# Cross attention with 32 array rows per head, without masked copies of the queries

**Profile.** The page is one execution under the profiler, slowest core; times in us unless marked ns, Lnnn a source line. Parts: engine busy times, 40 slices in busy tenths (PEclk is TensorE's granted clock), DMA queues, the critical chain, the costliest instruction groups (busy, mean ns, idle before and its releaser), DMA issues. The chain is left out here.

```text
span 1191.9 us, 28654 instructions
## 1 busy us (share of the span) xinstructions
PE 1064.8 (89%) x8018; PEld 594.3 (50%) x8018; DVE 935.3 (78%) x2146; ACT 640.5 (54%) x1405; POOL 663.8 (56%) x1223
## 2 busy tenths in 40 slices
PE   2988888874998999999999999999979999999984
PEld 1455444443444545544544544544435566566653
DVE  4888888973777877878878878878848889889882
ACT  1677777751666766766767767766741122212211
POOL 2777777746665676676666666666201342432342
PEclk9999999986999999999999999999989999999998
DMA  2111111211223121111121121111130011011101
GB/s 71 40 58 53 53 53 53 62 55 38 82 74 93 52 55 49 51 56 48 52 56 47 52 56 48 51 53 43 33 98 18 18 36 54 18 54 54 36 18 35
DMA packets 78916, 60.27 MB, mean 51 GB/s; under 512 B 14736, under 2 KB 77584, under 8 KB 78864
## 3 DMA queue, kind: packets, MB, share of 16 engines
q1 hardware_dynamic: 78864, 59.63, 17.2%
HBM read 34.15 MB, written 12.58 MB: 39 GB/s over the span
## 5 line engine op out<-in xcount | busy, mean ns | idle before, releaser
L1155 DVE TENSOR_REDUCE b_rowmax<-b_psS 128x2 f32<-128x512 f32 x512 | 340.4, 685 | 117.1 <-PE b_psS L915 115.0
L1087 ACT ACTIVATE b_prob<-b_psT 128x512 f32<-128x512 f32 x512 | 298.6, 598 | 93.2 <-PE b_psT L947 91.2
L1286 POOL TENSOR_SCALAR b_qbd<-b_dense,w_headmask 96x256 f16<-96x256 f16 x512 | 239.8, 487 | 107.6 <-DMA b_dense<-b_parts 107.6
L915 PE MATMUL b_psS<-b_dense,b_qbd 96*128 96x256 f16 x1024 | 200.3, 277 | 12.4 <-POOL b_qbd L1286 10.7
L947 PE MATMUL b_psT<-b_qbd,b_dense 97*128 97x512 f16 x512 | 195.4, 382 | 1.1 <-DMA b_qbd<-b_shiftT 1.1
L1641 POOL TENSOR_TENSOR c_h<-c_h,c_key 128x512 f32<-128x512 f32 x64 | 79.2, 1270 | 201.2 <-DVE c_key L1590 201.2
L961 PE MATMUL b_psO<-b_prob,b_vaug 128*32 128x256 f32 x2048 | 163.6, 391 | 0.2 <-ACT b_prob L1087 0.2
L1515 ACT ACTIVATE c_th<-c_psG 128x512 f32<-128x512 f32 x64 | 38.2, 597 | 206.4 <-PE c_psG L1458 206.4
L915 PEld LDWEIGHTS b_psS<-b_dense,b_qbd 96*128 96x128 f16 x1024 | 79.5, 98 | 106.2 <-issue 65.2
L1469 PE MATMUL c_psD<-w_wd,c_h 128*128 128x256 f32 x512 | 116.5, 387 | 9.0 <-POOL c_h L1641 9.0
L733 POOL TENSOR_SCALAR a_kbd<-a_qkT,a_headmask 128x256 f32<-128x256 f32 x256 | 116.9, 478 | 0.0
(11 more groups left out here) (144 smaller groups left out, 1808.8 us busy)
## 6 DMA issues: line engine op xcount, KB each, us to landing
b_dense<-b_parts SPq DMA_DIRECT2D x384, 32.0 KB, 1.9
a_xin<-in_x_dram SPq DMA_DIRECT2D x32, 128.0 KB, 2.1
a_xres<-in_x_dram SPq DMA_DIRECT2D x32, 128.0 KB, 2.0
x_dram<-w_a_xout SPq DMA_DIRECT2D x32, 128.0 KB, 1.9
w_b_xin<-x_dram SPq DMA_DIRECT2D x32, 128.0 KB, 2.1
w_b_cin<-in_ctx_dram SPq DMA_DIRECT2D x32, 128.0 KB, 2.1
b_xres<-x_dram SPq DMA_DIRECT2D x32, 128.0 KB, 2.0
x_dram<-w_b_xout SPq DMA_DIRECT2D x32, 128.0 KB, 1.9
```

The costliest lines, as they stand in the source:

```text
L915: mm = pe.matmul(psS[h % 2][:, tt, :], qbd[0:96, t.k, b, g, hh, tt * P:tt * P + P], dense[0:96, t.k, b, g, 1, :], start=True, stop=True)
L1087: act.activation(prob[:, c // 2, c % 2, :, :], psT[c % 2][:, :, :], ACT.Exp, scale=SCALE_B).then_inc(s_exp, 1)
L1155: nc.vector.tensor_reduce(rowmax[:, b, h // 4, h % 4, :], psS[h % 2][:, :, :], AX.X, ALU.max).then_inc(s_max, 1)
L1286: ins = nc.gpsimd.tensor_scalar(qbd[0:96, t.k, b, g, hh, :], dense[0:96, t.k, b, g, 0, :], W["headmask"][0:96, hh:hh + 1], 1.0, ALU.mult, ...
```

**Starting point.**

- median of three runs: 1192.21 us
- lowest and highest: 1191.51, 1192.3 us
- span of the profiled execution: 1191.9 us
- busy over the span: PE, DVE, ACT, POOL: 1064.8, 935.3, 640.5, 663.8 us
- cross attention, 298 to 868 us: PE, DVE, ACT, POOL: 542.2, 452.0, 395.6, 369.5 us of 570
- granted clock of TensorE in that stretch: 1.00

**Reference program.**

```
def _L0_xattn_ref(x, c, Wq, bq, Wk, bk, Wv, bv, Wo, bo):
    q = split_heads(_proj(x, Wq, bq))          # (64, 8 heads, 256, 8)
    k = split_heads(_proj(c, Wk, bk))
    v = split_heads(_proj(c, Wv, bv))
    q = _apply_rotary(q_emb, q)
    k = _apply_rotary(k_emb, k)
    scores = jnp.einsum('bhtc,bhsc->bhts', q, k) / math.sqrt(K_CH)
    p_attn = jax.nn.softmax(scores, axis=-1)
    out = jnp.einsum('bhts,bhsc->bhtc', p_attn, v)
    out = out.transpose(0, 1, 3, 2).reshape(b, N_HEADS * K_CH, t_t)
    return _proj(out, Wo, bo)
...
x = _layernorm(x + _L0_attn_ref(x, ...), axis=-1)
x = _layernorm(x + _L0_xattn_ref(x, ctx_2048, ...), axis=-1)
x = _layernorm(x + _L0_ffn_ref(x, ...), axis=-1)
```

**Change tried.** The three stacked products of a head now lie in 32 array rows of their own (24 used, and a 25th for the negated maxima), four heads side by side, so the masked copies fall away. The stacked layout is made by a write of the parts to device memory (planes) and a read back. One step issues four matmuls: half of a head's scores, half of the transposed scores of another head (two row groups further on, of the tile before), and the second halves. All transposed products now run one iteration later than the maxima. The weighted values are issued in four blocks of eight instead of eight blocks of four. The rotary products, the biases, and the split into parts move to GpSimd, as does the final scaling; ScalarE copies both projections out of PSUM. VectorE negates the maxima in the reduction itself, and adds the value bias in one operation instead of four. The setup also permutes weights, builds a bias table and fills constant rows of the planes; the pipeline starts three tiles ahead and ends three behind, where it was two.

```diff
+            def shift_rows(t, b):
+
+                sp.wait_ge(s_mTc, 2 * t.n + b + 1)
+                sp.sem_inc(s_past_sp, 1)
+                sp.dma_start(dense[24:P:32, t.k, b, 0, :, :].rearrange("p g (c t) -> p (g c) t", c=2),
+                             shiftT[:, b, :]).then_inc(s_shift[b][t.k], 16)
+
+            def write_planes(t):
+
+                sp.wait_ge(s_lo, t.n + 1)
+                sp.sem_inc(s_past_sp, 1)
+                if t.since(2):
+                    for b in range(2):
+                        m, v = landed(s_dense[b], t.at(-2))
+                        sp.wait_ge(m, v)
+                        sp.sem_inc(s_past_sp, 1)
+                for r, of in enumerate([(0, 2), (1, 2), (1, 3)]):
+                    for i in range(2):
+                        sp.dma_start(planes[t.k, i, :, r, :, :], parts[:, of[i], :]).then_inc(s_planes[t.k], 16)
+
+            def dense_rows(t, b):
+
+                m, v = landed(s_planes, t, 6)
+                sp.wait_ge(m, v)
+                sp.sem_inc(s_past_sp, 1)
+                if t.since(2):
+                    sp.wait_ge(s_ST, 16 * (t.n - 2) + 8 * b + 8)
+                sp.sem_inc(s_past_sp, 1)
+                sp.dma_start(dense[:, t.k, b, :, :, :].rearrange("p i g t -> p i (g t)"),
+                             planes[t.k, :, 4 * b:4 * b + 4, :, :, :].rearrange("i h r (d g) t -> (h r d) i (g t)", g=2)
+                             ).then_inc(s_dense[b][t.k], 16)
...
+            def scores_and_turned(t, u, b, h):
+
 
                 g, hh = h // 4, h % 4
...
+                turned = (hh + 2) % 4
+                q, j = slice(32 * hh, 32 * hh + 24), slice(32 * turned, 32 * turned + 25)
+                for half in range(2):
+                    if t is not None:
+                        c = 16 * t.n + 8 * b + h
+                        if half == 0:
+                            if h == 0:
+                                m, v = landed(s_dense[b], t)
+                                pe.wait_ge(m, v)
+                            if t.since(1) or b > 0 or h >= 2:
+                                pe.wait_ge(s_max, c - 1)
+                        mm = pe.matmul(psS[h % 2][:, half, :], dense[q, t.k, b, 0, g, half * P:half * P + P],
+                                       dense[q, t.k, b, 1, g, :], start=True, stop=True)
+                        if half == 1:
+                            mm.then_inc(s_S, 1)
+                    if u is not None:
+                        c = 16 * u.n + 8 * b + h
+                        if half == 0:
+                            if h == 0:
+                                m, v = landed(s_shift[b], u)
+                                pe.wait_ge(m, v)
+                            if u.since(1) or b > 0 or h >= 2:
+                                pe.wait_ge(s_exp, c - 1)
+                        mm = pe.matmul(psT[h % 2][:, half, :], dense[j, u.k, b, 1, g, half * P:half * P + P],
+                                       dense[j, u.k, b, 0, g, :], start=True, stop=True)
+                        if half == 1:
+                            mm.then_inc(s_ST, 1)
...
+            def shift_turn(t, b):
+
+                pe.wait_ge(s_max, 16 * t.n + 8 * b + 8)
+                if b == 0:
+                    if t.since(1):
+                        pe.wait_ge(s_mTc, 2 * t.n)
+                    else:
+                        pe.wait_ge(s_vaug, t.n + 1)
+                elif t.at(1).there():
+                    pe.wait_ge(s_vaug, t.n + 2)
+                else:
+                    pe.wait_ge(s_mTc, 2 * t.n + 1)
+                pe.transpose(psN16[0:16, 0:P], negmax[:, b, :], W["ident16"][:, :]).then_inc(s_mT, 1)
+
+            def weighted(t, b, g):
+
+                n = 4 * t.n + 2 * b + g
+                pe.wait_ge(s_exp, 4 * n + 4)
...
+                if t.since(1) or b > 0:
+                    pe.wait_ge(s_U, n - 1)
+                for st in range(2):
+                    for hh in range(4):
+                        mm = pe.matmul(psO[g][32 * hh:32 * hh + 32, 0:T], vaug[:, t.k, 16 * st + 8 * b + 4 * g + hh, :],
+                                       prob[:, g, hh, st, :], start=(st == 0), stop=(st == 1), skip_group_check=True,
+                                       tile_position=(0, 32 * hh))
                 mm.then_inc(s_PV, 1)
...
             def project_v(t):
...
+                m, v = landed(s_vin, t)
+                pe.wait_ge(m, v)
+                if t.at(2).there():
+                    pe.wait_ge(s_swp, t.n + 3)
+                else:
+                    pe.wait_ge(s_mTc, 2 * (t.n - 1) + 1)
                 for st in range(2):
...
+                    mm = pe.matmul(psN[:, st * P:st * P + P], vin[:, t.k, st * P:st * P + P], W["wv"][:, :],
...
+                    scores_and_turned(it if it.there() else None, pv if pv.there() else None, n // 8, n % 8)
+                    if n == 0 and it.at(2).there():
+                        project_swapped(it.at(2))
+                    if n == 1 and pv2.there():
+                        weighted(pv2, 1, 1)
+                    if n == 2 and it.at(2).there():
+                        project_qk(it.at(2))
+                    if n == 3 and it.there():
+                        project_v(it)
+                    if n == 4 and pv.there():
+                        shift_turn(pv, 1)
+                    if n == 5 and pv.there():
+                        weighted(pv, 0, 0)
+                    if n == 6 and pv2.there():
+                        unorm_turn(pv2, 1)
+                    if n == 8 and pv2.there():
+                        out_turn(pv2)
+                    if n == 9 and pv.there():
+                        weighted(pv, 0, 1)
+                    if n == 10 and pv2.there():
+                        project_o(pv2)
+                    if n == 11 and it.there():
+                        shift_turn(it, 0)
+                    if n == 13 and pv.there():
+                        weighted(pv, 1, 0)
+                    if n == 14 and pv.there():
                         unorm_turn(pv, 0)
...
+                act.activation(shiftT[:, b, :], psN16[0:16, 0:P], ACT.Copy).then_inc(s_mTc, 1)
+
+            def exps(t, b, h):
+                c = 16 * t.n + 8 * b + h
+                act.wait_ge(s_ST, c + 1)
+                if h % 4 == 0 and (t.since(1) or b > 0):
+                    act.wait_ge(s_PV, 4 * t.n + 2 * b + h // 4 - 1)
+                act.activation(prob[:, h // 4, (h + 2) % 4, :, :], psT[h % 2][:, :, :], ACT.Exp,
                                scale=SCALE_B).then_inc(s_exp, 1)
...
+            def take_plain(t):
+                act.wait_ge(s_qk, t.n + 1)
+                if t.since(1):
+                    act.wait_ge(s_ropec, t.n)
+                act.activation(plain[:, :, :].rearrange("p i t -> p (i t)"), psM[:, :], ACT.Copy).then_inc(s_plain, 1)
...
+                    if pv.there():
+                        exps(pv, n // 8, n % 8)
+                    if n == 1 and it.at(2).there():
+                        take_swapped(it.at(2))
+                    if n == 2 and pv2.there():
+                        take_sums(pv2, 1, 1)
+                    if n == 3 and it.at(2).there():
+                        take_plain(it.at(2))
+                    if n == 5 and pv.there():
+                        shift_rows(pv, 1)
+                    if n == 6 and pv.there():
+                        take_sums(pv, 0, 0)
+                    if n == 9 and pv2.there():
+                        take_out(pv2)
+                    if n == 10 and pv.there():
                         take_sums(pv, 0, 1)
...
+                    if n == 12 and it.there():
+                        shift_rows(it, 0)
+                    if n == 14 and pv.there():
                         take_sums(pv, 1, 0)
...
             def maxima(t, b, h):
                 c = 16 * t.n + 8 * b + h
+                if h == 0 and t.since(1):
+                    dve.wait_ge(s_mT, 2 * (t.n - 1) + b + 1)
                 dve.wait_ge(s_S, c + 1)
...
+                g, hh = h // 4, h % 4
+                nc.vector.tensor_reduce(negmax[:, b, 4 * hh + 2 * g:4 * hh + 2 * g + 2], psS[h % 2][:, :, :], AX.X,
+                                        ALU.max, negate=True).then_inc(s_max, 1)
...
             def values(t):
                 dve.wait_ge(s_v, t.n + 1)
...
-                    dve.wait_ge(s_PV, 8 * (t.n - 1))
-                for st in range(2):
-                    for b in range(2):
-                        ins = nc.vector.tensor_tensor(
-                            vaug[:, t.k, b, st, :, 0:8],
-                            psN[:, st * P + b * CHB:st * P + (b + 1) * CHB].rearrange("p (h d) -> p h d", h=NHB),
-                            W["bv"][:, :].rearrange("p (h d) -> p h d", h=NHB), ALU.add)
-                ins.then_inc(s_vaug, 1)
+                    dve.wait_ge(s_PV, 4 * (t.n - 1))
+                nc.vector.tensor_tensor(vaug[:, t.k, :, 0:8], psN[:, 0:T].rearrange("p (x d) -> p x d", d=8),
```

(144 more changed lines are left out.)

252 lines of the change are left out of this document (56 added, 196 removed).

**After the run.** The kernel now needs 4.6% more time.

The changed kernel takes 1248.51 us (median of five runs, 1241.38 to 1251.96) against 1192.3 us before (now the median of five; the 1192.21 above is that of three): 1.046 times as long, with a 95% interval of 1.043 to 1.049. The forecast was 1138 us, in a range from 1102 to 1175 us. The profiled execution has a span of 1239.4 us, 47.5 us above the 1191.9 us of before; its mean granted clock is 0.904, where the four other runs had 0.891 to 0.896, and it is the fastest of the five.

The account below looks back on a forecast made before the run. TensorE was taken to bound the cross attention; tiles of 16.0 instead of 17.8 us save 32 x 1.8 = 57 us, less a few us at the stage's ends, giving 1138 us, range 1102 to 1175 us.

Parts of the forecast that it names:

- 16.0 us for a tile of the cross attention: Cross attention: a tile was to fall from 17.8 to 16.0 us, 57 us less over 32 tiles.
- the full granted clock of the stage before: Cross attention: TensorE counted as busy for 542.2 of 570 us at full granted clock, with no term for a change.
- the ends of the stage: Start and end of the cross attention: longer lead, drain and the way through memory take back a few us.
- The overlap of the row groups: Cross attention scores: two row groups work at once, so a tile's 16 steps cost about 3.7 us instead of 7.2.
- the ordered wait in mid-tile: Mid-tile, before step 8: entry 1's negated maxima wait for VectorE's value addition, then transpose, copy and transfer; priced at 0.8 us.
- The tail that was named for the other side: Cross attention: no overlap of row groups, and 0.8 us added to 17.8 a tile; about 1218 us, chance of slower 0.10.

**Why the prediction was wrong.**

The prediction reckoned 16.0 us for a tile of the cross attention where the kernel before took 17.8, and 57 us less in all. It took the full granted clock of the stage before as given and had no term for it. That is the step that failed, and it made the loss. With the clock held up by added products the changed kernel still came only to 1.002 times before, so the forecast gain failed by other terms too. In the profiled execution, 103 us above the forecast, about 49 us are half clock within the tiles, 37 us a tile at full clock that shrank by 0.65 instead of 1.8 us (32 x 1.15), and 18 us the ends of the stage (20.7 us, of which the forecast had about 3).

**The main cause is TensorE's clock.** The changed kernel makes its score products over 24 or 25 of the array's 128 rows, where the kernel before had 96 and 97. With them the granted clock fell from 1.00 to 0.89 in the middle of the stage: again and again TensorE ran for 17 us at half clock (1.2 instead of 2.4 GHz), and a tile that met such a stretch took 23.3 instead of 17.3 us. Summed over the tiles of the profiled execution that is about 49 us, as much as its whole loss of 47.5 us. With extra products over all 128 rows put into the idle moments, which are pure added work, the stretch from 400 to 800 us ran at full clock and the kernel took 1196.1 instead of 1248.5 us. The same extra products over 24 rows brought it only to 1219.0 us. With both kinds of score product on the same 24 rows, so that they could not overlap, TensorE was busy for 375 of 400 us and yet at half clock throughout, and the kernel took 1634.7 us; with nothing changed there but the rows, 128 for 24 (each product then sums four heads), it was at full clock and took 1206.2 us, although it was busy for only 365 of the 400 us. The Trainium skill, on its page "TensorE: Matmul & The Clock Gate", in the part on the HAM clock gate, says that the clock follows how busy TensorE has recently been. By that rule the idle moments would be to blame. They have a part here, since filling them with narrow products gave 30 of the 52 us. But the run at half clock with 375 of 400 us busy shows that a busy row in the profile isn't enough.

**The overlap of the row groups was predicted rightly, its worth was not.** The prediction took 3.5 us a tile from it. The products do start together: from the start of a step to the block behind it it is 0.32 us, where it was 0.45 us before in front of a block over the whole array. The same page of the Trainium skill, in its part on packing small matmuls, says that products in distinct row groups run at once. Here the trace agrees. But TensorE's busy time in a tile at full clock fell from 17.19 to 15.05 us, by 2.1 us instead of 3.5. The traces show where a part of it goes: a step with row groups is 0.13 us shorter than one of 128-row products one after another, but a block of transposes over the whole array behind it is 0.15 us longer (0.59 instead of 0.44 us), so the two together take 0.91 us as against 0.89, and nothing is gained there. A step and a block of weighted values together take 1.32 us as against 1.54, so there the gain is kept. And TensorE's standing time in the tile grew from 0.7 to 2.2 us, so that at full clock the tile fell only to 17.3 us, by 0.65 us instead of 1.8. The kernel with 128-row products that can't overlap had tiles of 18.05 us at full clock, so row groups and overlap together are worth 0.7 us a tile, 23 us over 32 tiles, less than half of what the clock took.

**The waits in the fixed order were undersized.** The prediction priced the ordered wait in mid-tile, where the transpose of the maxima stands behind the value addition, at 0.8 us inside a tile of 16.0. In a tile read from the trace of the changed kernel it was 1.11 us for the value addition plus 0.23 us for the transfer, and a second one of 0.50 us, for the normalised results, was not foreseen. With the orders changed so that these two fell away, a full-clock tile took 16.7 us and the kernel 1191.7 us: 0.6 us a tile at full clock, or about 19 us of the 56.8. Most of the rest is clock: from the first to the last score product the profiled execution was at half clock for 95 us, where the changed kernel had 162. Why it was less, the shorter idle time or the denser work, this run does not tell. A wait of 1.0 us a tile for ScalarE's copy of the results came in their place.

**The ends of the stage were undersized.** The prediction gave them "a few us". The first score product starts 6.4 us later (294.1 us; in the later runs, all of them edits of the changed kernel, it lies between 294.0 and 298.7 us), of which 4.5 us lie in the self attention before it (its last output starts at 273.6 instead of 269.1 us, which I did not test), and the drain from the last score product to the feed forward grew from 16.1 to 30.4 us. That is 20.7 us. Not all of it is the iteration more by which all transposed products now run later: the drain was at half clock for 24.7 of its 30.4 us. At full clock for nearly all of it the drain took 25.5 us in the kernel with wide products in the gaps and 23.4 us in that with 128-row score products, so about 7 to 9 us go to the iteration and 5 to 7 us to the clock. In the kernel with wide products what the shorter tiles gain, the ends give away (its first score product starts 11.0 us later than before), and it stands at 1.002 times before.

**The tail that was named for the other side was another one.** It was the case that the row groups don't overlap, at 1218 us. They do overlap; the loss came from a quantity that the sum did not contain.

What stays open is why the narrow products leave the clock up in some tiles and not in others, and whether it is the number of rows that counts, the use of row groups, or what the added rows carry; no run had products of between 25 and 96 rows. Of the remaining 0.7 us between 16.0 and 16.7 us a tile, the wait of 1.0 us for ScalarE's copy, the waits for VectorE's maxima (6.5 of 100 us in the run with the orders changed) and the changes between shapes of products are candidates, but no run took any of them away.

**What to carry to other kernels.**

When a change makes TensorE's products use fewer rows, treat the granted clock as a term of the sum: the stage ran at full clock with 96-row products and lost it with 24-row ones, and half clock in a quarter of the tiles ate more than the overlap gave. Price the overlap of row groups from one step to the next with the block between them, not from the products alone. Read the clock row before the wait rows, and test it cheaply by putting wide products, whose results nobody reads, into idle moments: if the kernel gets faster by doing more, it is the clock. A deeper software pipeline is paid at the end of the stage, here with 7 to 9 us at full clock for one iteration more.

**What the runs showed of the hardware.**

TensorE can be busy for 94% of a stretch and stay at half clock for as long as the stage lasts: 1,024 us in the run with both products on one row group of 24 rows, against full clock with 128 rows in the same order. Two float16 products of 256 columns on different row groups start within 0.01 us of each other and the next pair 0.12 us later. In the run with the two ordered waits taken away, the eight products of two steps in a row, on four row groups, start between 521.79 and 521.93 us, and the next block starts at 522.12 us. Over all 128 rows the same products run one after another, 0.11 to 0.12 us from start to start:

```profile
520.67 0.28 PE L960 MATMUL b_psS<-b_dense 128*128 128x256 f16 x1
520.79 0.27 PE L972 MATMUL b_psT<-b_dense 128*128 128x256 f16 x1
520.90 0.27 PE L960 MATMUL b_psS<-b_dense 128*128 128x256 f16 x1
```
